# Cross-attention over 128 sequences on one core: the last value transpose behind the value products, the third key evacuation in two halves

## The chip, the cores and the metric

The kernel runs on one NeuronCore of one Trainium2 chip. The metric is the device time of one launch in microseconds (us), as the median of the runs; lower is better. Engines are named as in the profile: PE is TensorE (matmuls), PEld its weight loads, DVE is VectorE, ACT is ScalarE, POOL is GpSimd, SP issues the DMAs.

## The reference

What is computed is a cross-attention with four context segments, each with key and value weights and a softmax of its own, whose results are added:

```python
q = _heads(hidden_states @ to_q_w)                       # x: (128, 128, 320), 20 heads of 16
h_txt = _sdpa(q, _heads(ehs_txt @ to_k_w), _heads(ehs_txt @ to_v_w))              # tokens 0..76
h_obj = _sdpa(q, _heads(ehs_obj @ to_k_object_w), _heads(ehs_obj @ to_v_object_w))  # 77..80
h_oth = _sdpa(q, _heads(ehs_oth @ to_k_others_w), _heads(ehs_oth @ to_v_others_w))  # 81..84
h_ip = _sdpa(q, _heads(ehs_ip @ to_k_ip_w), _heads(ehs_ip @ to_v_ip_w))             # 85..127
out = _merge(h_txt) + _merge(h_obj) + _merge(h_oth) + _merge(h_ip)
out = out @ to_out_w + to_out_b + residual
```

All arrays are float32. There are 128 sequences of 128 queries and 128 context tokens; the context has 512 channels.

## The kernel before, in words

The 128 sequences are worked in 32 **groups** `g` of 4. A group has 5 **units** of 16 (sequence, head) pairs, `UNITS` at line 21 of the program: unit 0 holds heads 0 to 7 and unit 1 heads 8 to 15 of the first two sequences, unit 2 the last four heads of all four, units 3 and 4 are like 0 and 1 for the last two sequences. The program of each engine is a list of 5 **slots** per group (`slot(g, n)`), written out by hand; engines meet only at semaphores. Group 0 and the last three are unrolled, the others run in a hardware loop.

What happens to a unit: PE makes its scores (`scores`, L908 to L922, 16 matmuls on PE); DVE takes maxima and subtracts them (`shift`, L692 and L696); ACT takes the exponentials (L521); DVE sums and inverts (L710, L711, L721); POOL multiplies the probabilities by the inverses (`scale`, L405 and L408); SP copies them in two halves from `probs` to `probs_r` by DMA (`move`, L294); PE transposes them in four quarters (`transpose_p`, L952), each into one of two PSUM banks used in turn (`ring_ps`), and ACT copies each quarter to `pT` (`copy_pT`, L537). A transpose waits until the quarter two before it in the ring has been copied (`wait_ring`). In slot n PE makes the scores of the unit n + 2 and transposes the unit n - 1, counted through the groups. So slot 4 of group g holds scores (g+1, 1), and slot 0 of the next group starts with scores (g+1, 2), that is unit 2, which needs the third key block.

Beside this run the **jobs**, each into one of two other PSUM banks (`job_ps`), in the order `BANKS` (line 50): three query blocks (`query`), five key and value blocks (`context_last` L836, `context_first` L858 and L861), four value transposes (`turn_values`, L905) and four output projections (`project`, L985). A job waits until the one two before it in its bank order has been emptied (`wait_bank`). Keys and values come in 640 rows, as five blocks of 128; the third block ("kv", 2) is half keys (rows 0 to 63) and half values (rows 64 to 127). ACT empties it with four copies of 64 partitions to `k_T[2]` (L493, one for each parity `a` and half) and one to `vT` (`evacuate_values`, L501). `job_emptied` counts the emptied jobs; for the third block it is raised by the copy to `vT` alone.

```python
for k in range(3):
    last = pe.transpose(ps[:, k * P:(k + 1) * P], vT[:, k, i, :], ident[:, :])
last.then_inc(job_filled, 1)
```

These lines of `turn_values(g, i)` give the values of sequence i of the group. ACT copies them into `v_pad` (L476). The last one, i = 3, has the bank of the projection of sequence 3 of the group before, and so waits for `y_made`, which DVE raises when it has added the residual (`add_residual`, L733). It is used by the products `values(g+1, 1, 2)` and `(g+1, 1, 3)` in slot 1 of the next group. The products in slot 4, `values(g, 4, 0)` and `(g, 4, 1)` (L970, 80 matmuls), need the first two value transposes and all of units 0 to 2 in `pT`.

SP's list around this: in slot 0 it loads the next group's context (`load_c`, L257, 1 MB) when the fifth key and value block of the present one is done, then the two halves of unit 0 (L294). POOL's: at the end of slot 4 `x_low` (L394) of the first query channel, after ACT's `x_high` (L515); in slot 0 two `oT_low` (L415), the scaling of unit 0, two more `x_low`; all three `x_low` are needed by `query(g+1, 0)` in slot 1.

Of the kernel before, what the change touches and what calls it, by code (L numbers as in the profile page):

```python
# [15 lines left out]
NB = 4  # L16
# [78 lines left out]
def xattn_kernel(nc: bass.Bass, x, xT, cT, cT_small, wq, wk, wv, wko, wvo, wkt, wvt, wki, wvi, wo, bo, out):  # L95
# [9 lines left out]
    with ExitStack() as stack:  # L105
# [6 lines left out]
        def sem(name):  # L112
            return stack.enter_context(nc.semaphore(name))
# [83 lines left out]
        small_loaded = sem("small_loaded")  # L197
        job_filled = sem("job_filled")
        job_emptied = sem("job_emptied")
        moved = [sem(f"moved{i}") for i in range(2)]  # L200
        res_loaded = [sem(f"res_loaded{i}") for i in range(2)]
        s_filled = sem("s_filled")
# [259 lines left out]
        def _(act):  # L462
            def evacuate(g, job):

                kind, i = job
                ps = job_ps[bank_of(g, job)]
                tokens = ps[:, :].rearrange("p (b t) -> p b t", b=NB)
                act.wait_ge(job_filled, job_count(g, job))
                if kind == "v":

                    if isinstance(g, int) and (g, i) == (0, 0):
                        act.wait_ge(v_pad_cleared, 1)

                    after(act, pv_filled, (g - 1) * NB + i + 1)
                    dst = v_pad[:, i, :, :].rearrange("p (a e) (f d) -> p a (e f) d", e=2, f=2)
                    act.activation(dst[:, :, 0:4:3, :], ps[:, P - CT:3 * P].rearrange("p (a e d) -> p a e d", e=2, d=D),  # L476
                                   ACT.Copy).then_inc(job_emptied, 1)
                elif kind == "q":

                    after(act, s_filled, (g - 1) * NU + (4, 5, 3)[i])  # L480
                    act.activation(q_T[i][:, :], ps[:, 0:(NB * S, NB * S, NB // 2 * S)[i]], ACT.Copy).then_inc(job_emptied, 1)
                elif i < 2:

                    after(act, s_filled, (g - 1) * NU + (4, 5)[i])
                    act.activation(k_T[i][:, 0, :, :], tokens, ACT.Copy, scale=parity[:, 0:1])  # L485
                    act.activation(k_T[i][:, 1, :, :], tokens, ACT.Copy, scale=parity[:, 1:2]).then_inc(job_emptied, 1)
                elif i == 2:

                    after(act, s_filled, (g - 1) * NU + 3)
                    for a in range(2):  # L490
                        for half in range(2):
                            at = half * CT
                            act.activation(k_T[2][at:at + CT, a, :, :], tokens[0:CT, 2 * half:2 * half + 2, :], ACT.Copy,  # L493
                                           scale=parity[0:CT, a:a + 1])
                else:
                    act.activation(vT[:, i - 2, :, :], tokens, ACT.Copy).then_inc(job_emptied, 1)

            def evacuate_values(g):

# [81 lines left out]
                act.activation(w0[0][:, :, m * P:(m + 1) * P], w0_raw[:, :, m * P:(m + 1) * P], ACT.Copy)\  # L581
                   .then_inc(w0_hi_made, 1)
            evacuate(0, ("kv", 1))
            evacuate(0, ("kv", 2))
            evacuate_values(0)
            act.wait_ge(w_o_loaded, 16 * 3)
            act.activation(w_o[0][:, :, :], wo_raw[:, :, :], ACT.Copy).then_inc(wo_hi_made, 1)
# [1 line left out]
            def slot(g, n):  # L589

                if n == 2 and live(g + 1, G):
                    c_high(g + 1, 1)
                nxt, u = unit_of(g, n + 1)
                if live(nxt, G):
                    exponent(nxt, u)
                if n == 0:
                    if live(g, G):
                        evacuate(g, ("kv", 3))
                    copy_pT(g, n, 0)
                    copy_pT(g, n, 1)  # L600
                    if live(g + 1, G) and not (isinstance(g, int) and g == 0):
                        x_high(g + 1, 1)
                        x_high(g + 1, 2)
                    if live(g, G):
                        evacuate(g, ("kv", 4))
                    copy_pT(g, n, 2)
                    copy_pT(g, n, 3)
                if n == 1:
                    if live(g - 1, G):
                        copy_oT(g - 1, n, 2)  # L610
                        copy_oT(g - 1, n, 3)
                    if live(g + 1, G):
                        evacuate(g + 1, ("q", 0))
                    copy_pT(g, n, 0)
                    if live(g, G):
                        evacuate(g, ("v", 0))
                    copy_pT(g, n, 1)
                    if live(g + 1, G):
                        c_high(g + 1, 0)
                    copy_pT(g, n, 2)  # L620
                    if live(g, G):
                        evacuate(g, ("v", 1))
                    copy_pT(g, n, 3)
                if n == 2:
                    if live(g - 1, G):
                        oT_high(g - 1, 2)
                    if live(g + 1, G):
                        evacuate(g + 1, ("q", 1))
                    copy_pT(g, n, 0)
                    if live(g - 1, G):  # L630
                        oT_high(g - 1, 3)
                    copy_pT(g, n, 1)
                    if live(g + 1, G):
                        evacuate(g + 1, ("kv", 0))
                    copy_pT(g, n, 2)
                    copy_pT(g, n, 3)
                if n == 3:
                    if live(g + 1, G):
                        evacuate(g + 1, ("q", 2))
                    copy_pT(g, n, 0)  # L640
                    if live(g + 1, G):
                        evacuate(g + 1, ("kv", 1))
                    copy_pT(g, n, 1)
                    copy_pT(g, n, 2)
                    if live(g, G):
                        evacuate(g, ("v", 2))
                    copy_pT(g, n, 3)
                    if live(g, G):
                        evacuate(g, ("v", 3))
                if n == 4:  # L650
                    if live(g, G):
                        copy_oT(g, n, 0)
                        copy_oT(g, n, 1)
                    copy_pT(g, n, 0)
                    if live(g, G):
                        oT_high(g, 0)
                        oT_high(g, 1)
                    if live(g + 1, G):
                        evacuate(g + 1, ("kv", 2))
                    copy_pT(g, n, 1)  # L660
                    if live(g + 1, G):
                        evacuate_values(g + 1)
                    copy_pT(g, n, 2)
                    copy_pT(g, n, 3)
                    if live(g + 2, G):
                        x_high(g + 2, 0)
# [114 lines left out]
        def _(pe):  # L781
# [126 lines left out]
            def scores(g, u):  # L908

                m, pair = UNITS[u]  # L910
                if u < 3:

                    pe.wait_ge(job_emptied, job_count(g, ("kv", m)))

                after(pe, shifted, g * NU + u)
                for s in range(2):
                    b = s if pair is None else 2 * pair + s
                    for j in range(NRG):
                        rows = slice(j * RG, (j + 1) * RG)
                        last = pe.matmul(s_rows[:, j, s, :, :], q_T[m][rows, b * S:(b + 1) * S], k_T[m][rows, :, b, :],  # L920
                                         start=True, stop=True)
                last.then_inc(s_filled, 1)  # L922
# [87 lines left out]
            def slot(g, n):  # L1010
# [42 lines left out]
                if n == 3:  # L1053
                    if live(g + 1, G):
                        query(g + 1, 2)
                        context_last(g + 1, 1)
                    transpose_p(g, n, 0)
                    if live(g + 1, G):
                        context_first(g + 1, 1)
                    transpose_p(g, n, 1)  # L1060
                    project(g, 3)
                    transpose_p(g, n, 2)
                    if live(g, G):
                        turn_values(g, 2)
                    transpose_p(g, n, 3)
                    if live(g, G):
                        turn_values(g, 3)
                if n == 4:
                    values(g, n, 0)
                    values(g, n, 1)  # L1070
                    if live(g + 1, G):
                        context_last(g + 1, 2)
                    transpose_p(g, n, 0)
                    if live(g + 1, G):
                        context_first(g + 1, 2)
                    transpose_p(g, n, 1)
                    if live(g + 1, G):
                        context_last(g + 1, 3)
                    transpose_p(g, n, 2)
                    transpose_p(g, n, 3)  # L1080
# [36 lines left out]
```

## Time and profile before

| what | value |
|---|---|
| median of 3 runs | 1577.02 us (1576.48 to 1578.32) |
| profiled execution, its own time | 1577.81 us |
| its span, first to last instruction | 1576.0 us |
| mean granted TensorE clock | 0.994 of full speed |
| PE / PEld busy | 1507.0 us (96%) / 1332.9 us (85%) |
| DVE, ACT, POOL busy | 1282.5 us (81%), 1145.8 us (73%), 981.0 us (62%) |
| DMA | 282.30 MB, 179 GB/s |
| chain that ended last | PE 74%, DVE 9%, issue 9%, ACT 5%, DMA 2% |

The profile is of one execution. Busy times are sums over all instructions of an engine; matmuls are pipelined, so start times of consecutive PE rows tell more than their durations. The chain is followed back from the last instruction through whatever released each step.

### The profile page before, as it was taken

The numbers are of one execution on the slowest core, as the hardware profiler recorded it, in microseconds if no ns is written. First come the engines' busy times: TensorE is split into PE (matmuls) and PEld (weight loads), VectorE is DVE, ScalarE is ACT, GpSimd is POOL, SyncE is SP. The second block draws the span as 40 slices with busy tenths as digits, with TensorE's granted clock in tenths as the row PEclk, the third lists the DMA queues.
The fourth block names the chain that finished last, engine by engine and source line by source line (L and its number), as shares of the span: only waits on it lengthen the run. The fifth ranks groups of instructions, "written<-read, shape, count | busy, mean of one in ns | idle before, by whom it ended". The sixth has DMA issues, their size and how long they took to land.

```text
span 1576.0 us, 44937 instructions
## 1 busy us (share of the span) xinstructions
PE 1507.0 (96%) x16248; PEld 1332.9 (85%) x16248; DVE 1282.5 (81%) x1744; ACT 1145.8 (73%) x1926; POOL 981.0 (62%) x779
## 2 busy tenths in 40 slices
PE   7989999999999999999999999999999999999996
PEld 3578888888888888888888888888888888888886
DVE  2588888888888888888888888888888888888883
ACT  2277777777777777777777777777777777777773
POOL 1356765656765665766665666565676566576644
PEclk9999999999999999999999999999999999999997
DMA  7245545445544445544544554544554444554443
GB/s 278 83 173 190 198 164 194 177 155 202 201 166 175 187 156 204 188 181 160 200 164 183 188 193 163 199 171 160 202 198 164 180 182 154 207 192 181 162 163 128
DMA packets 106592, 282.30 MB, mean 179 GB/s; under 512 B 11393, under 2 KB 56898, under 8 KB 102466
## 3 DMA queue, kind: packets, MB, share of 16 engines
q1 hardware_dynamic: 106562, 281.88, 48.0%
q8 instruction: 21, 0.34, 0.1%
q14 instruction: 9, 0.07, 0.0%
HBM read 90.56 MB, written 23.51 MB: 72 GB/s over the span
## 4 chain that ended last, share of the span: by engine, by line
PE 74%; DVE 9%; issue 9%; ACT 5%; DMA 2%; SPq 0%; POOL 0%; DVEq 0%; ACTq 0%
PE job_ps L858 14%; PE s_ps L920 11%; PE ring_ps L970 9%; PE job_ps L985 9%; PE ring_ps L952 8%; PE job_ps L836 8%; PE job_ps L889 6%; DVE l_seg L710 4%; PE job_ps L905 2%; PE ring_ps L795 2%; ACT k_T L493 2%; DVE probs L692 2%; PE job_ps L892 2%; ACT pT L537 1%; PE job_ps L861 1%
## 5 line engine op out<-in xcount | busy, mean ns | idle before, releaser
L405 POOL TENSOR_TENSOR probs<-probs,rl 128x1232 f32<-128x1232 f32 x320 | 579.4, 1835 | 137.1 <-DVE rl L721 137.1
L678 DVE TENSOR_REDUCE m_seg<-s_ps 128x16 f32<-128x1232 f32 x320 | 355.6, 1154 | 211.5 <-PE s_ps L920 211.5
L537 ACT ACTIVATE pT<-ring_ps 128x512 f32<-128x512 f32 x640 | 379.9, 600 | 168.2 <-PE ring_ps L952 162.3
L952 PE MATMUL ring_ps<-ident_r,probs_r 128*128 128x128 f32 x2560 | 331.5, 253 | 33.8 <-ACT pT L537 25.1
L692 DVE TENSOR_TENSOR probs<-s_ps,m_seg 128x1232 f32<-128x1232 f32 x320 | 353.6, 1147 | 0.0
L710 DVE TENSOR_REDUCE l_seg<-probs 128x16 f32<-128x1232 f32 x320 | 352.2, 1142 | 0.0
L952 PEld LDWEIGHTS ring_ps<-ident_r,probs_r 128*128 128x128 f32 x2560 | 288.6, 146 | 51.5 <-ACT pT L537 36.0
L521 ACT ACTIVATE probs<-probs 128x2048 f32<-128x2048 f32 x160 | 305.7, 1910 | 1.0 <-DVE probs L696 1.0
L858 PE MATMUL job_ps<-c,w 128*128 128x312 f32 x1860 | 304.8, 313 | 0.5 <-POOL c L386 0.5
L394 POOL TENSOR_TENSOR x_lo<-x_raw,x_hi 128x512 fp32r<-128x512 f32 x93 | 118.7, 1291 | 286.4 <-ACT x_hi L515 286.4
L858 PEld LDWEIGHTS job_ps<-c,w 128*128 128x128 f32 x1860 | 269.2, 188 | 11.0 <-issue 10.3
L836 PE MATMUL job_ps<-c_in,w 128*128 128x172 f32 x1280 | 225.9, 319 | 0.0
L836 PEld LDWEIGHTS job_ps<-c_in,w 128*128 128x128 f32 x1280 | 188.0, 189 | 20.0 <-issue 20.0
L985 PE MATMUL job_ps<-w_o,oT 128*128 128x320 f32 x1152 | 202.9, 321 | 0.6 <-DVE y_all L733 0.6
L920 PE MATMUL s_ps<-k_T,q_T 32*128 32x256 f32 x2560 | 183.3, 400 | 8.1 <-ACT vT L501 4.5
L985 PEld LDWEIGHTS job_ps<-w_o,oT 128*128 128x128 f32 x1152 | 172.5, 191 | 2.2 <-DVE y_all L733 0.8
L415 POOL TENSOR_TENSOR oT<-oT_raw,oT 128x384 fp32r<-128x384 f32 x128 | 127.5, 1009 | 49.5 <-ACT oT L562 49.5
L970 PEld LDWEIGHTS ring_ps<-pT,v_pad 128*32 128x32 f32 x5120 | 137.8, 111 | 22.3 <-ACT pT L537 12.0
L970 PE MATMUL ring_ps<-pT,v_pad 128*32 128x128 f32 x5120 | 155.1, 276 | 1.4 <-ACT pT L537 1.4
L386 POOL TENSOR_TENSOR c<-c_in,c 128x624 fp32r<-128x624 f32 x62 | 87.7, 1415 | 84.7 <-ACT c L507 84.7
L920 PEld LDWEIGHTS s_ps<-k_T,q_T 32*128 32x128 f32 x2560 | 116.0, 184 | 28.0 <-issue 13.6
L485 ACT ACTIVATE k_T<-job_ps,parity 128x512 f32<-128x512 f32 x64 | 44.2, 691 | 95.4 <-PE job_ps L861 95.4
(67 smaller groups left out, 1550.8 us busy)
## 6 DMA issues: line engine op xcount, KB each, us to landing
probs_r<-probs SPq DMA_DIRECT2D x320, 512.0 KB, 2.9
c_in<-in_cT SPq DMA_DIRECT2D x32, 1024.0 KB, 5.4
x_raw<-in_xT SPq DMA_DIRECT2D x32, 768.0 KB, 4.4
x_res<-in_x SPq DMA_DIRECT2D x128, 160.0 KB, 2.9
out<-y_all SPq DMA_DIRECT2D x128, 160.0 KB, 3.1
small<-small_scratch SPq DMA_DIRECT2D x31, 80.0 KB, 5.1
small_scratch<-pT SPq DMA_DIRECT2D x1, 2400.0 KB, 10.5
c_few<-in_cT_small SPq DMA_DIRECT2D x1, 768.0 KB, 6.2
```

The source lines that it names most:

```text
L405: pool.tensor_tensor(pr[:, :, a:e], pr[:, :, a:e], r[:, :, s:s + 1].broadcast_to((P, UH, e - a)), ALU.mult)
L521: act.activation(pr, pr, ACT.Exp, scale=SCALE).then_inc(exp_done, 1)
L537: act.activation(pT[:, h:h + QH, :], ring[:, :].rearrange("p (h s) -> p h s", h=QH), ACT.Copy)\
L678: dve.tensor_reduce(m_seg[:, :, k:k + 1], s_heads[:, :, a:e], axis=AX.X, op=ALU.max).then_inc(max_reduced, 1)
L692: dve.tensor_tensor(pr[:, :, a:e], s_heads[:, :, a:e], m_seg[:, :, k:k + 1].broadcast_to((P, UH, e - a)), ALU.subtract)
L710: dve.tensor_reduce(l_seg[:, :, s:s + 1], pr[:, :, a:e], axis=AX.X, op=ALU.add)
L836: pe.matmul(dst[:, :, a:e], w3[:, k, i * P:(i + 1) * P], c_in[:, k, :, a:e], start=(k == 0), stop=(k == CK - 1))
L858: pe.matmul(dst[:, :, 0:W0], w0[a][:, k, m], c0[c][:, k, :, :], start=(k == 0 and (a, c) == (0, 0)), stop=(k == CK - 1 and (a, c) == (1, 0)))
L920: last = pe.matmul(s_rows[:, j, s, :, :], q_T[m][rows, b * S:(b + 1) * S], k_T[m][rows, :, b, :], start=True, stop=True)
L952: last = pe.transpose(ring_ps[at % 2][:, k * S:(k + 1) * S].bitcast(fp32r), probs_r[:, q * QH + k, :], ident_r[:, :])
L970: last = pe.matmul(ring_ps[at % 2][a * VW:(a + 1) * VW, k * S:(k + 1) * S], v_pad[:, b, h, :], pT[:, buf * UH + i, :], start=(e == 0), sto ...
L985: last = pe.matmul(ps[:, 0:C], oT[a][:, s % 2, k, :], w_o[c][:, k, :], start=(k == 0 and (a, c) == (0, 0)), stop=(k == 2 and (a, c) == (1, ...
```

## The change

The fourth value transpose and its evacuation by ACT leave the end of slot 3: PE now does the transpose after the products of slot 4, ACT the copy after the two copies of those products. The four key copies of the third block become two calls of two, one before `copy_pT(g, 4, 1)` and one after it; each call raises a new semaphore `k2_made`, and the scores of unit 2 wait for both calls of their group in place of `job_emptied`.

```diff
+        k2_made = sem("k2_made")
...
-                elif i == 2:
-
-                    after(act, s_filled, (g - 1) * NU + 3)
-                    for a in range(2):
-                        for half in range(2):
-                            at = half * CT
-                            act.activation(k_T[2][at:at + CT, a, :, :], tokens[0:CT, 2 * half:2 * half + 2, :], ACT.Copy,
-                                           scale=parity[0:CT, a:a + 1])
...
+            def evacuate_third(g, a):
+
+                job = ("kv", 2)
+                tokens = job_ps[bank_of(g, job)][:, :].rearrange("p (b t) -> p b t", b=NB)
+                if a == 0:
+                    act.wait_ge(job_filled, job_count(g, job))
+
+                    after(act, s_filled, (g - 1) * NU + 3)
+                for half in range(2):
+                    at = half * CT
+                    last = act.activation(k_T[2][at:at + CT, a, :, :], tokens[0:CT, 2 * half:2 * half + 2, :], ACT.Copy,
+                                          scale=parity[0:CT, a:a + 1])
+                last.then_inc(k2_made, 1)
...
-            evacuate(0, ("kv", 2))
+            for a in range(2):
+                evacuate_third(0, a)
...
                     copy_pT(g, n, 3)
-                    if live(g, G):
-                        evacuate(g, ("v", 3))
                 if n == 4:
                     if live(g, G):
                         copy_oT(g, n, 0)
                         copy_oT(g, n, 1)
+                        evacuate(g, ("v", 3))
                     copy_pT(g, n, 0)
                     if live(g, G):
                         oT_high(g, 0)
                         oT_high(g, 1)
                     if live(g + 1, G):
-                        evacuate(g + 1, ("kv", 2))
+                        evacuate_third(g + 1, 0)
                     copy_pT(g, n, 1)
                     if live(g + 1, G):
+                        evacuate_third(g + 1, 1)
                         evacuate_values(g + 1)
...
-                if u < 3:
+                if u < 2:
 
                     pe.wait_ge(job_emptied, job_count(g, ("kv", m)))
+                elif u == 2:
+                    pe.wait_ge(k2_made, 2 * g + 2)
...
                     transpose_p(g, n, 3)
-                    if live(g, G):
-                        turn_values(g, 3)
                 if n == 4:
                     values(g, n, 0)
                     values(g, n, 1)
+                    if live(g, G):
+                        turn_values(g, 3)
                     if live(g + 1, G):
                         context_last(g + 1, 2)
```

The order of instructions on **PE**, from the end of slot 3 into slot 4 of an unrolled group, before (L985 is the projection of sequence 3, L952 a quarter of probabilities, L905 a value transpose, L920 scores, L970 products, L836 the third key and value block):

```order
L985 MATMUL job_ps<-w_o,oT 128x320 x9
L952 MATMUL ring_ps<-ident_r,probs_r 128x128 x4
L905 MATMUL job_ps<-ident,vT 128x128 x3
L952 MATMUL ring_ps<-ident_r,probs_r 128x128 x4
L905 MATMUL job_ps<-ident,vT 128x128 x3
L920 MATMUL s_ps<-k_T,q_T 128x256 x8
L970 MATMUL ring_ps<-pT,v_pad 32x128 x40
L836 MATMUL job_ps<-c_in,w 128x4x43 x4
```

The same stretch of PE in the changed program, whose line numbers are higher by 8 to 10:

```order
L995 MATMUL job_ps<-w_o,oT 128x320 x9
L962 MATMUL ring_ps<-ident_r,probs_r 128x128 x4
L913 MATMUL job_ps<-ident,vT 128x128 x3
L962 MATMUL ring_ps<-ident_r,probs_r 128x128 x4
L930 MATMUL s_ps<-k_T,q_T 128x256 x8
L980 MATMUL ring_ps<-pT,v_pad 32x128 x40
L913 MATMUL job_ps<-ident,vT 128x128 x3
L844 MATMUL job_ps<-c_in,w 128x4x43 x4
```

The second value transpose of the stretch has moved from ahead of the scores to behind the products.

The order on **ACT** in slot 4 of the same group, before (L521 exponentials, L548 and L551 copies of the products, L562 their high part, L493 the third key block, L537 a quarter of `pT`, L501 the third block's values):

```order
L476 ACTIVATE v_pad<-job_ps 128x10x2x16
L521 ACTIVATE probs<-probs 128x2048
L548 ACTIVATE oT_raw<-ring_ps 128x256
L551 ACTIVATE oT_raw<-ring_ps 64x128 x2
L548 ACTIVATE oT_raw<-ring_ps 128x256
L537 ACTIVATE pT<-ring_ps 128x512
L562 ACTIVATE oT<-oT_raw 128x384 x2
L493 ACTIVATE k_T<-job_ps,parity 64x256 x4
L537 ACTIVATE pT<-ring_ps 128x512
L501 ACTIVATE vT<-job_ps 64x512
```

And in the changed program:

```order
L528 ACTIVATE probs<-probs 128x2048
L555 ACTIVATE oT_raw<-ring_ps 128x256
L558 ACTIVATE oT_raw<-ring_ps 64x128 x2
L555 ACTIVATE oT_raw<-ring_ps 128x256
L477 ACTIVATE v_pad<-job_ps 128x10x2x16
L544 ACTIVATE pT<-ring_ps 128x512
L569 ACTIVATE oT<-oT_raw 128x384 x2
L501 ACTIVATE k_T<-job_ps,parity 64x256 x2
L544 ACTIVATE pT<-ring_ps 128x512
L501 ACTIVATE k_T<-job_ps,parity 64x256 x2
L508 ACTIVATE vT<-job_ps 64x512
```

The copy to `v_pad` has gone behind the copies of the products, and one `pT` copy now stands between the two pairs of key copies. No instruction is added or dropped on PE, ACT, DVE, POOL or SP.

## Rows read from the trace of the kernel before

**Rows 1.** The page, busy time of each engine over the span.

```profile
PE 1507.0 (96%) x16248; PEld 1332.9 (85%) x16248; DVE 1282.5 (81%) x1744; ACT 1145.8 (73%) x1926; POOL 981.0 (62%) x779
```

**Rows 2.** Waits, whole span: who waited for whom, total us, times, longest us.

```profile
PE ring_ps L952 <- ACT pT L537: 25.1, 34, 1.5
...
PE job_ps L905 <- DVE y_all L733: 11.4, 30, 0.4
...
PE s_ps L920 <- ACT vT L501: 4.5, 28, 0.2
```

**Rows 3.** Timeline of PE, slots 3 and 4: start, length, row, idle before it.

```profile
803.42 0.54 PE L952 MATMUL ring_ps<-ident_r,probs_r 128*128 128x128 f32 x4
804.34 0.55 PE L905 MATMUL job_ps<-ident,vT 128*128 128x128 f32 x3 [0.38 <-DVE y_all L733]
804.81 1.15 PE L920 MATMUL s_ps<-k_T,q_T 32*128 32x256 f32 x16
805.89 2.39 PE L970 MATMUL ring_ps<-pT,v_pad 128*32 128x128 f32 x80
808.21 1.44 PE L836 MATMUL job_ps<-c_in,w 128*128 128x172 f32 x8
...
811.72 0.52 PE L952 MATMUL ring_ps<-ident_r,probs_r 128*128 128x128 f32 x4
...
813.20 0.57 PE L952 MATMUL ring_ps<-ident_r,probs_r 128*128 128x128 f32 x4
814.50 0.53 PE L952 MATMUL ring_ps<-ident_r,probs_r 128*128 128x128 f32 x4 [0.73 <-ACT pT L537]
815.19 1.15 PE L920 MATMUL s_ps<-k_T,q_T 32*128 32x256 f32 x16 [0.16 <-ACT vT L501]
```

**Rows 4.** Timeline of ACT over the same two slots.

```profile
804.17 0.60 ACT L537 ACTIVATE pT<-ring_ps 128x512 f32<-128x512 f32 x1
...
809.97 0.60 ACT L537 ACTIVATE pT<-ring_ps 128x512 f32<-128x512 f32 x1 [1.24 <-PE ring_ps L952]
...
811.92 1.91 ACT L493 ACTIVATE k_T<-job_ps,parity 64x256 f32<-64x256 f32 x4 [0.52 <-PE job_ps L861]
813.85 0.60 ACT L537 ACTIVATE pT<-ring_ps 128x512 f32<-128x512 f32 x1
814.47 0.59 ACT L501 ACTIVATE vT<-job_ps 64x512 f32<-64x512 f32 x1
```

**Rows 5.** Timeline of PE in slot 1 of the next group.

```profile
827.57 0.50 PE L889 MATMUL job_ps<-x_hi,w_q 128*128 128x512 f32 x1
...
829.53 0.46 PE L952 MATMUL ring_ps<-ident_r,probs_r 128*128 128x128 f32 x4
...
832.25 0.52 PE L905 MATMUL job_ps<-ident,vT 128*128 128x128 f32 x3
832.52 0.54 PE L952 MATMUL ring_ps<-ident_r,probs_r 128*128 128x128 f32 x4
832.99 1.15 PE L920 MATMUL s_ps<-k_T,q_T 32*128 32x256 f32 x16
```

**Rows 6.** Timeline of POOL in slot 0: first and last row of one unbroken stretch.

```profile
816.77 1.30 POOL L394 TENSOR_TENSOR x_lo<-x_raw,x_hi 128x512 fp32r<-128x512 f32 x1 [8.73 <-ACT x_hi L515]
...
823.93 2.53 POOL L394 TENSOR_TENSOR x_lo<-x_raw,x_hi 128x512 fp32r<-128x512 f32 x2
```

**Rows 7.** Timeline of SP: the context load, and the two halves of unit 0.

```profile
822.39 0.33 SPq L257 DMA_DIRECT2D c_in<-in_cT  x1
...
824.11 1.13 SPq L294 DMA_DIRECT2D probs_r<-probs  x2
```

**Rows 8.** DMA issues of that stretch (the load, then the first half): us to landing.

```profile
c_in<-in_cT SPq DMA_DIRECT2D x1, 1024.0 KB, 5.4
...
probs_r<-probs SPq DMA_DIRECT2D x1, 512.0 KB, 5.2
```

**Rows 9.** All 320 issues of line L294 over the span.

```profile
DMA to landing us min/median/max: 2.9/2.9/7.0
```

## The prediction

> **What bounds the kernel now.** I read the busy times first, then the waits of PE, then the timeline of one group in the middle of the span. PE is busy for 96% of the span, DVE for 81%, ACT for 73%, POOL for 62% [rows 1]. Over most of a group the start of each PE row follows from the row before it, with no wait. Of DVE's work the waits of PE name the residual alone [rows 2]. The places where PE stands still are few and regular. Three concern this change [rows 2]: 30 waits of a value transpose for DVE's `y_all` (11.4 us, 0.38 each), 34 waits of a probability transpose for ACT's copy to `pT` (25.1 us), 28 waits of the scores for ACT's copy to `vT` (4.5 us, 0.16 each). The timeline shows them once per group: 0.38 us at 804.34, 0.73 us at 814.50, 0.16 us at 815.19 [rows 3]. 31 groups have the last two (group 0's blocks are made in the prologue, outside the slots); 31 times 0.73 is 22.6 of the 25.1 us. A microsecond saved there reaches the end only if nothing behind it is nearly late, so I looked for that as well.
>
> **First edit: the value transpose goes behind the products.** Before, from the last quarter of slot 3 to the third key block: 803.42 to 804.34 is 0.92 with the wait in it, then 0.47 for the value transpose up to the scores, 1.08 for the scores, 2.32 for the products, so 4.79 us up to 808.21 [rows 3]. After, the scores follow the quarter directly. In slot 1 the same pair, quarter then scores with a value transpose ahead, takes 832.99 - 832.52 = 0.47 [rows 5]. Scores and products keep 1.08 and 2.32. The value transpose now stands between products and key block. Its cost there is unseen: 0.27 if what follows starts as early as a quarter does (832.25 to 832.52, rows 5), 0.47 if as late as the scores do [rows 3]. I take 0.37, the middle, since the key block is another kind of matmul but needs no change to 32-row tiles. New stretch: 0.47 + 1.08 + 2.32 + 0.37 = 4.24, a gain of 0.55 per group. Its bounds are 0.65 (with 0.27) and 0.38 (the wait alone, if every other start keeps its distance). It applies 30 times: 16.5 us, bounds 11.4 to 19.5.
>
> What it could uncover: the products need the last `pT` quarter, whose copy ends at 804.77 [rows 4]. They would start at 803.42 + 0.47 + 1.08 = 804.97, so 0.20 is left; nothing. The residual, done just before 804.34, is needed 3 us later than now: covered. ACT's copy to `v_pad`, about 0.4 us, goes into the 1.24 us in which ACT waited for the next quarter [rows 4], and behind it the key copies still have the 0.52 us of idle time ahead of them: covered. If both gaps were gone, it would cost its 0.4 on the key copies.
>
> In the last group no residual delays the transpose, and the moved work lies between the products and a quarter that PE wants at once: I charge 0.4 us once.
>
> **Second edit: the key copies in two pairs.** All is set by ACT from 811.92 on, when the block is there [rows 4]. Before: four copies, 0.48 each up to 813.85; the `pT` copy, which frees the bank for the last quarter at 814.50; 0.62 later the copy to `vT`, done at 815.06; the scores 0.13 later [rows 3, 4]. After: two copies to 812.88, the `pT` copy to 813.48 (its quarter, at 811.72 + 0.52, is done before that [rows 3]), two copies from 813.50 to 814.45, then the scores at 814.45 + 0.13 = 814.58. The copy to `vT` leaves the path. The last quarter, wanted at most 0.47 after 813.20, that is by 813.67, finds its bank free at 813.48, so the 0.73 wait goes. Quarter and scores would be ready at 813.67 + 0.47 = 814.14, so PE now waits some 0.45 for `k2_made`: the old wait is not all won, part of it moves to the scores. Gain 815.19 - 814.58 = 0.61 per group, 31 times: 18.9 us. Bounds: the step from `pT` copy to the next may be 0.50 as at other places where ACT rows overlap (gain 0.73, 22.6 us), or passing from 128 to 64 partitions and back costs 0.12 more (0.49, 15.2 us).
>
> **What is late next.** ACT's work from 811.92 has the same length, so POOL's stretch from 816.77 on, released by `x_hi`, stays where it is while PE comes 0.61 earlier. Two users of it:
> - `x_lo` is complete at 823.93 + 2.53 = 826.46 [rows 6]; the query block that needs it starts at 827.57 [rows 5], then 826.96. 0.5 left; nothing.
> - The first half of unit 0 is issued at 824.11 and lands 5.2 us later, at 829.31, for a quarter that starts at 829.53 [rows 5, 7, 8]. It leaves 0.22 and would be 0.4 late if its landing stayed. But 5.2 is far over the median of 2.9 for this transfer [rows 9]: it lies behind the 1 MB context load, issued at 822.39 and landed at 827.79 [rows 7, 8]. That load is released by PE, so it comes 0.61 earlier too, and what waits behind it gains up to as much. Bounds for the give-back: 0 and 0.4 (0.6 if the weights want it before the matmul) per group. I take 0.05, near the lower end, since the landing follows the load's by 1.5 us: 1.5 us in all.
>
> The Trainium skill bears on this ("DMA: Bandwidth & Descriptors", Queues, rings and completion order): descriptors of one ring are consumed in order, and both transfers here are on SP's. By that rule the half moves with the load in full and the give-back is 0; the trace agrees as far as it goes, the landings at 827.79 and 829.31 being in order of issue.
>
> **The sum.** 16.5 + 18.9 - 0.4 - 1.5 = 33.5 us. Against the profiled execution's own 1577.81 that is 1544.3; the median of the runs is 0.8 lower, and from it the forecast is **1543.5 us**. I call it the same if it is within 0.2%, 3.2 us, which is about what a measurement of this kernel can tell from no change.
>
> **The rivals.**
> - *The landing stays with POOL.* The half of unit 0 lands 5.2 us after its issue whatever the load does, and PE waits 0.4 to 0.6 in slot 1 of each group. For it: issue is tied to POOL and ACT, and only 0.22 is left. Against: the 2.9 median, and the order of landings. Time: 1543.5 + 30 x 0.4 - 1.5 = 1554, to 1560. Chance 0.15.
> - *One edit gives nothing.* Either the products wait for the last `pT` copy by all that the scores gained (0.20 us is a thin margin if weight loads want it earlier), or the key copies lose in switching what they gain. Time: 1577.0 - 16.5 = 1560.5, or 1577.0 - 18.9 = 1558. Against: both stretches were laid out from rows with something to spare. Chance 0.07.
> - *No change.* The scores waited in truth for something else than `vT` and `pT`, so the new semaphore renames a wait and the transpose costs behind the products what its wait cost. 1577. Both releases are within 0.05 to 0.13 us of the waiting rows, which speaks against it. Chance 0.02.
> - *Slower.* The earlier load and the half of unit 0 collide with more behind them (output and residual transfers of the same queue), and the half takes the 7.0 us that is the longest in the profile [rows 9]. It would land at 831.1 for a quarter wanted at 828.9: 2.2 us lost per group against 1.16 won, 30 times 1.04, 1577 + 31 = 1608. It decides at a landing of about 6 us (824.11 + 6 is 828.9 + 1.16). Against: the median 2.9, and 5.2 with the load in front already. Chance 0.04.
> - The forecast's own case has 0.72.
>
> **How the numbers follow.** Within the forecast's case the bounds give gains of 11.4 + 15.2 - 0.4 - 1.5 = 24.7 to 19.5 + 22.6 - 0.4 = 41.7, so 1535 to 1552; both ends at once are unlikely, 1538 is enough below. Above, the range takes in most of the first rival: 1556. Faster by over 0.2%: 0.72 + 0.15 + 0.07 = 0.94. Same: 0.02. Slower: 0.04.
>
> **What the changed profile would show.** Right: no wait of L913 for `y_all`; the pair quarter to scores at the end of slot 3 at about 0.47 us; the wait of the last quarter of slot 4 for `pT` gone; a new wait of L930 (scores) for the key copies, about 0.45 us, 31 times or so; scores of unit 2 starting 2.66 us after the key copies in place of 3.27; L962 in slot 1 waiting for a DMA hardly at all. Wrong: a wait of L980 (products) for `pT`, of L962 for `probs_r` every group, or of L897 (the query block) for `x_lo`; ACT copies of the third block that start later after the key block is done than now; a value transpose that takes over 0.5 us behind the products.

## The result, and the profile after

| | before | changed |
|---|---|---|
| median, us | 1577.67 (1576.48 to 1578.44, 4 runs) | 1537.97 (1536.11 to 1538.51, 4 runs) |
| ratio, 95% interval | | 0.9747 (0.9730 to 0.9764) |
| span of the profiled execution, us | 1576.0 | 1535.8 |

The kernel became 39.7 us faster, 2.5%. The forecast was 1543.5 us with a range of 1538.0 to 1556.0: the way was right, the gain of 33.5 us was 6.2 us too small, and the time lies just below the range.

The page of the changed kernel, busy time of each engine and the chain that ended last (compare [rows 1]):

```profile
PE 1494.5 (97%) x16248; PEld 1332.0 (87%) x16248; DVE 1282.9 (84%) x1744; ACT 1139.7 (74%) x1926; POOL 980.4 (64%) x779
...
PE 90%; ACT 4%; issue 2%; DMA 2%; POOL 1%; SPq 1%; DVE 0%; ACTq 0%
```

The work is the same, the span is shorter. DVE had 9% of the chain and has none now: the path no longer runs through the residual.

The waits of PE in the changed kernel, whole span (compare [rows 2]):

```profile
PE s_ps L930 <- ACT k_T L501: 10.5, 31, 0.4
...
PE ring_ps L962 <- ACT pT L544: 4.3, 4, 1.7
```

The 30 waits for `y_all` are gone, and so are 30 of the 34 for a `pT` copy; the new wait for the key copies comes 31 times, as foretold, but with 0.34 and not 0.45 us.

The timeline of PE, end of slot 3 and slot 4 of one group (compare [rows 3]):

```profile
829.24 0.54 PE L962 MATMUL ring_ps<-ident_r,probs_r 128*128 128x128 f32 x4
829.70 1.15 PE L930 MATMUL s_ps<-k_T,q_T 32*128 32x256 f32 x16
830.78 2.39 PE L980 MATMUL ring_ps<-pT,v_pad 128*32 128x128 f32 x80
833.10 0.55 PE L913 MATMUL job_ps<-ident,vT 128*128 128x128 f32 x3
833.48 1.33 PE L844 MATMUL job_ps<-c_in,w 128*128 128x172 f32 x8
834.53 0.57 PE L962 MATMUL ring_ps<-ident_r,probs_r 128*128 128x128 f32 x4
...
837.25 1.40 PE L844 MATMUL job_ps<-c_in,w 128*128 128x172 f32 x8
838.37 0.92 PE L962 MATMUL ring_ps<-ident_r,probs_r 128*128 128x128 f32 x8
839.63 1.15 PE L930 MATMUL s_ps<-k_T,q_T 32*128 32x256 f32 x16 [0.34 <-ACT k_T L501]
```

And ACT over the end of it (compare [rows 4]):

```profile
837.09 0.95 ACT L501 ACTIVATE k_T<-job_ps,parity 64x256 f32<-64x256 f32 x2 [0.52 <-PE job_ps L869]
838.07 0.60 ACT L544 ACTIVATE pT<-ring_ps 128x512 f32<-128x512 f32 x1
838.56 0.94 ACT L501 ACTIVATE k_T<-job_ps,parity 64x256 f32<-64x256 f32 x2
839.52 0.59 ACT L508 ACTIVATE vT<-job_ps 64x512 f32<-64x512 f32 x1
```

The two quarters at 838.37 run as one row of eight: nothing lies between them. Scores now start 2.54 us after the first key copy, against 3.27 before. The scores of unit 1 come at 784.27 and 829.70, 45.43 us apart; the same place before (804.81 and 851.63) gives 46.82. From the scores of unit 2 of group 1 to those of group 31, 30 groups, it is 1404.36 us before (112.75 to 1517.11) and 1363.89 now (112.39 to 1476.28): 40.5 us less. With 0.36 gained ahead of it and 0.65 lost behind it this is the 40.2 us between the spans.

That is 1.35 per group on average, less than the 1.39 of a group in the middle. Over half of the missing 1.2 us is one wait in the last but one group, for the first half of unit 0, that the groups before it don't have:

```profile
1445.31 0.51 PE L962 MATMUL ring_ps<-ident_r,probs_r 128*128 128x128 f32 x4 [0.68 <-DMA probs_r<-probs]
```

That half landed 5.5 us after its issue at 1439.62, against 4.7 in the middle of the span.

### The profile page after: what moved, and what is told of

Its sections match the earlier page's. It is cut to its first block, busy times and chain, and to the rows that moved or that the text cites. A ratio compares the mean times of both kernels' runs of the same rounds, so it can differ in the third digit from the quotient of the medians.

```text
span 1535.8 us, 44965 instructions
## 1 busy us (share of the span) xinstructions
PE 1494.5 (97%) x16248; PEld 1332.0 (87%) x16248; DVE 1282.9 (84%) x1744; ACT 1139.7 (74%) x1926; POOL 980.4 (64%) x779
## 4 chain that ended last, share of the span: by engine, by line
PE 90%; ACT 4%; issue 2%; DMA 2%; POOL 1%; SPq 1%; DVE 0%; ACTq 0%
PE job_ps L866 18%; PE job_ps L995 12%; PE s_ps L930 11%; PE ring_ps L962 11%; PE job_ps L844 10%; PE ring_ps L980 10%; PE job_ps L897 6%; PE job_ps L913 3%; PE job_ps L883 3%; PE ring_ps L803 2%; ACT k_T L501 2%; PE job_ps L900 2%; ACT pT L544 1%; PE job_ps L869 1%; DMA probs_r<-probs 1%
## 5 line engine op out<-in xcount | busy, mean ns | idle before, releaser
L962 PE MATMUL ring_ps<-ident_r,probs_r 128*128 128x128 f32 x2560 | 325.1, 253 | 12.5 <-DMA probs_r<-probs 8.1
L844 PE MATMUL job_ps<-c_in,w 128*128 128x172 f32 x1280 | 222.7, 317 | 0.0
L930 PE MATMUL s_ps<-k_T,q_T 32*128 32x256 f32 x2560 | 183.9, 401 | 13.8 <-ACT k_T L501 10.5
```

Of the source, the lines that this page charges most:

```text
L844: pe.matmul(dst[:, :, a:e], w3[:, k, i * P:(i + 1) * P], c_in[:, k, :, a:e], start=(k == 0), stop=(k == CK - 1))
L962: last = pe.transpose(ring_ps[at % 2][:, k * S:(k + 1) * S].bitcast(fp32r), probs_r[:, q * QH + k, :], ident_r[:, :])
```

## The experiments

All are measured against the kernel before, which was run again beside them on the same chip each time and took 1577.1 to 1577.5 us there; each edit is made on the kernel that is named.

**Each edit by itself.** `e1_transpose_only` is the kernel before with only this:

```diff
                     transpose_p(g, n, 3)
-                    if live(g, G):
-                        turn_values(g, 3)
                 if n == 4:
                     values(g, n, 0)
                     values(g, n, 1)
+                    if live(g, G):
+                        turn_values(g, 3)
```

and the same move of `evacuate(g, ("v", 3))` on ACT.

> The first edit alone: value transpose and its evacuation behind the products, key copies as before. Theory A (each edit gives what its own stretch shows in the changed kernel, 0.66 us per group here: 0.55 up to the start of the key block and 0.11 because the key block then runs from 0.38 after the transpose to its next quarter in 1.05 in place of 1.16): period of a group 46.82 - 0.66 = 46.16 us, total about 1577.7 - 30 x 0.66 + 0.6 = 1558.5. Theory B (the 0.11 belongs to the two edits together, or the edits overlap): period 46.27 or longer, total 1562 or more; if the gain of 39.7 us was nearly all from here, below 1550.

Measured: 1559.74 us (1554.71 to 1560.60), ratio 0.9880 (0.9861 to 0.9899), 17.5 us less. Scores of unit 1 at 794.04 and 840.20: a period of 46.16, as theory A had it. The total is 1.2 above its 1558.5 and 2.3 below the 1562 of theory B: A.

`e2_keys_only` is the changed kernel with that move taken back.

> The second edit alone: key copies in two pairs around the pT copy, scores of unit 2 wait for the new semaphore; the value transpose stays ahead of the scores. Theory A: 0.73 us per group, because the step from the pT copy to the next key copy is 0.50 and not 0.62: scores start 2.54 us after the first key copy in place of 3.27, total 1577.7 - 31 x 0.73 = 1555. Theory B (0.61 as predicted, the rest is from an overlap with the other edit): 2.66 us and 1559. In both, the value transpose still waits 0.38 for the residual, 30 times.

Measured: 1555.29 us (1554.34 to 1556.19), ratio 0.9864 (0.9848 to 0.9881), 22.0 us less, with the wait for the residual still there 30 times. Its key copies start at 800.95, the scores of unit 2 at 803.48: 2.53 us, theory A. The two edits by themselves give 17.5 and 22.0 us, 39.5 of the 39.7: they add up.

**The halves of the second edit.** `e3_semaphore_only` and `e4_split_only` both start from `e2_keys_only`:

```diff
# e3
                         evacuate_third(g + 1, 0)
+                        evacuate_third(g + 1, 1)
                     copy_pT(g, n, 1)
                     if live(g + 1, G):
-                        evacuate_third(g + 1, 1)
                         evacuate_values(g + 1)
# e4
-                if u < 2:
+                if u < 3:

                     pe.wait_ge(job_emptied, job_count(g, ("kv", m)))
-                elif u == 2:
-                    pe.wait_ge(k2_made, 2 * g + 2)
```

> Only the semaphore: all four key copies, then the pT copy, as before, but the scores of unit 2 wait for the key copies and not for vT. The last quarter still waits 0.73 us for the pT copy and starts 2.58 us after the first key copy; the scores follow it by 0.39 to 0.47. Theory A: scores at 2.97 to 3.05 in place of 3.27, a gain of 0.22 to 0.30 per group, total 1568.5 to 1571. Theory B (the wait named vT was spurious): no gain, 1577.5.

> Only the split: two key copies, pT copy, two key copies, vT, and the scores of unit 2 wait for vT (job_emptied) as before. Theory A: the last quarter no longer waits, but the scores start 0.60 + 0.13 after the start of vT, at 2.43 + 0.73 = 3.16 after the first key copy in place of 3.27: 0.11 per group, total 1574.3; a wait of the scores for vT of about 1.0 us takes the place of the 0.73. So neither half alone gives a third of the pair's 0.73, and together more than their sum. Theory B (the pT wait is what matters): most of the gain, 1560 or below.

Measured: e3 1573.71 us, ratio 0.9979 (0.9969 to 0.9989), 3.6 us less; e4 1573.50 us, ratio 0.9978 (0.9967 to 0.9989), 3.8 us less. PE's rows at the place, first e3, then e4:

```profile
813.46 0.54 PE L963 MATMUL ring_ps<-ident_r,probs_r 128*128 128x128 f32 x4 [0.76 <-ACT pT L544]
814.02 0.71 PE L931 MATMUL s_ps<-k_T,q_T 32*128 32x256 f32 x8
```

```profile
811.13 0.91 PE L961 MATMUL ring_ps<-ident_r,probs_r 128*128 128x128 f32 x8
813.01 0.71 PE L929 MATMUL s_ps<-k_T,q_T 32*128 32x256 f32 x8 [0.97 <-ACT vT L508]
```

e4 did what theory A said: the quarter's wait is gone and a wait of 0.97 for `vT` has come in its place. e3 gained 3.6 us where I expected 6.7 or more: I let the scores follow a quarter that had waited by 0.39 to 0.47, which is what they do behind one that ran on; they took 0.56. Neither theory had that number. It isn't a price of the wait alone: quarter and scores stand at the end of one group and the start of the next, and in the 27 places where the hardware loop jumps back between them the step is 0.56 or more, in the other four (into group 1 and into the last three) it is 0.47, though the quarter waited there too. So the 0.1 goes with the loop's jump behind a stalled quarter; why stays open. Together the halves give 22 us, apart 3.6 and 3.8: both waits hung on the same row of ACT copies, one behind the other, and taking one away only bared the next.

**Why the key block ran faster.** `e5_transpose_later` moves `turn_values(g, 3)` in the changed kernel once more, from ahead of `context_last(g + 1, 2)` to behind `transpose_p(g, n, 0)`, and ACT's copy behind `copy_pT(g, n, 0)`.

> The changed kernel with the fourth value transpose one step further on: behind the first quarter of slot 4, ahead of the second part of the third key block; ACT's copy to v_pad goes behind the pT copy of that quarter. Theory A (the unforeseen 0.11 us comes from where the value transpose stands: between the 32-column products and the key block it takes up a start-up cost that the key block otherwise pays): key block to next quarter 1.16 again in place of 1.05, the value transpose costs 0.27 to 0.35 where it now stands in place of 0.38. Period 45.44 + 0.11 - 0.03 to 0.11 = 45.44 to 45.52, total 1538 to 1540.5. Theory B (the key block is faster for another reason, as less traffic beside it): 1.05 stays, period 45.33 to 45.41, total 1534.5 to 1537.

Measured: 1535.72 us (1534.26 to 1539.19), ratio 0.9736 (0.9720 to 0.9752), not to be told from the changed kernel's. PE at the place:

```profile
834.46 1.43 PE L845 MATMUL job_ps<-c_in,w 128*128 128x172 f32 x8
835.62 0.58 PE L963 MATMUL ring_ps<-ident_r,probs_r 128*128 128x128 f32 x4
836.03 0.52 PE L914 MATMUL job_ps<-ident,vT 128*128 128x128 f32 x3
836.30 1.97 PE L867 MATMUL job_ps<-c,w 128*128 128x312 f32 x12
```

The key block, directly behind the products again, takes 1.16 to the next quarter; the value transpose takes 0.27 where it stands now. These rows are theory A's, and they speak against a key block that is faster for another reason. The period of 45.42 (scores of unit 1 at 831.07 and 876.49) lies between what the two theories gave, and the total in theory B's range. What is shown is the sum: the value transpose costs 0.27 net in either place, since from the start of the products to the quarter behind the key block it was 3.48 before (805.89 to 809.37) and is 3.75 in the changed kernel (830.78 to 834.53).

That the 0.11 is a start-up cost of whoever comes first behind the products is not shown. A key block of the same size behind a quarter takes 1.12 (837.25 to 838.37), so 0.04 of its 1.16 can be put down to the products. And in the last group of the changed kernel, where a quarter follows the value transpose in place of the key block, the transpose takes 0.30 behind the products, not 0.38:

```profile
1511.60 0.55 PE L913 MATMUL job_ps<-ident,vT 128*128 128x128 f32 x3
1511.90 0.88 PE L962 MATMUL ring_ps<-ident_r,probs_r 128*128 128x128 f32 x8
```

The other 0.07 or 0.08 belongs to the pair of value transpose and key block: the block starts that much later behind the transpose and is that much shorter.

**Where the 0.12 us of the key copies came from.** A `pT` copy was followed by `vT` after 0.62 us [rows 4], by a key copy after 0.50. `e10_upper_half_first` and `e11_upper_half_first_before` change only the order of the two halves in one call, on the changed kernel:

```diff
-                for half in range(2):
+                for half in ((0, 1), (1, 0))[a]:   # e10
+                for half in ((1, 0), (0, 1))[a]:   # e11
```

> The changed kernel, with the two key copies of the second call in the other order: first the one to partitions 64 to 127, then the one to 0 to 63. Theory A (a copy that writes from partition 64 on doesn't overlap the copy ahead of it: that is why vT followed the pT copy by 0.62 us before, and a key copy follows it by 0.50 now): the step becomes 0.60 to 0.62, scores of unit 2 start 2.65 us after the first key copy in place of 2.54, total 1538 + 31 x 0.11 = 1541.5. Theory B (it is something else about vT, as its size or that it has no scale): the step stays 0.50, total 1538.

> The changed kernel, with the two key copies of the first call in the other order (64 to 127, then 0 to 63), the second call as it is. Theory A (an ACT copy overlaps the one ahead of it by 0.1 us only where it starts at the same partition as that one, reading and writing; the step in e10_upper_half_first came from that): the pT copy now follows a copy to partition 0 and starts 0.86 us after the first key copy in place of 0.98; the key copies behind it are unchanged at 0.50; the scores of unit 2 start at 2.43 in place of 2.54. Total 1538 - 31 x 0.11 = 1534.6. Theory B (64-partition copies overlap nothing that follows them, whatever their partitions): the pT copy stays at 0.98, total 1538.

ACT's rows, first e10, then e11:

```profile
793.31 0.95 ACT L501 ACTIVATE k_T<-job_ps,parity 64x256 f32<-64x256 f32 x2 [0.52 <-PE job_ps L869]
794.28 0.60 ACT L544 ACTIVATE pT<-ring_ps 128x512 f32<-128x512 f32 x1
794.91 0.95 ACT L501 ACTIVATE k_T<-job_ps,parity 64x256 f32<-64x256 f32 x2
```

```profile
788.01 0.95 ACT L501 ACTIVATE k_T<-job_ps,parity 64x256 f32<-64x256 f32 x2 [0.52 <-PE job_ps L869]
788.86 0.58 ACT L544 ACTIVATE pT<-ring_ps 128x512 f32<-128x512 f32 x1
789.34 0.94 ACT L501 ACTIVATE k_T<-job_ps,parity 64x256 f32<-64x256 f32 x2
```

e10: the step behind the `pT` copy is 0.63, scores 2.68 us after the first key copy, 1541.23 us (1540.33 to 1542.19), ratio 0.9767 (0.9751 to 0.9783). e11: the `pT` copy comes 0.85 after the first key copy and not 0.98, scores at 2.39, 1532.48 us (1531.01 to 1534.04), ratio 0.9720 (0.9704 to 0.9736). Theory A both times: an ACT copy that starts at the partition of the one ahead overlaps it and starts some 0.12 us earlier than one that starts elsewhere. All four key copies read from partition 0 on, so in these two runs it is the partition written to that matters. e11's total is 2 us below its forecast; its period of 45.33 (scores of unit 2 at 790.40 and 835.73) is 0.11 below that of the changed kernel and accounts for 3.4 of the 5.5 us, the rest lies within the spread of the runs.

The Trainium skill has this, as a model, for VectorE ("VectorE: DVE Perf Modes", Two Vector instructions with no wait between them): an instruction whose input or output starts in another group of 32 partitions than that of the one before it is held until the earlier ones have finished. ACT's rows of e10 and e11 follow the same pattern.

**What holds the half of unit 0.** `e7_load_behind_moves` issues SP's `load_c(g + 1)` and `load_small(g + 1)` behind `move(g, 0, 0)` and `move(g, 0, 1)`.

> The changed kernel, with SP's 1 MB context load and the small one issued behind the two halves of unit 0 and not ahead of them. Theory A (the first half lands late because it stands behind the load in the same queue): it lands 2.9 to 3.2 us after its issue in place of 4.7, the load itself 5 to 6 us after its own, later, issue; total unchanged within 2 us (1536 to 1540), since the quarter was in time already, unless ACT's high part of the context now waits for the load. Theory B (the landing is long for another reason, such as other transfers or the place in slot 0): it stays at 4.5 or more.

Measured: 1541.01 us (1538.58 to 1545.46), ratio 0.9777 (0.9755 to 0.9800). DMA issues of one group, first half and load:

```profile
probs_r<-probs SPq DMA_DIRECT2D x1, 512.0 KB, 2.9
...
c_in<-in_cT SPq DMA_DIRECT2D x1, 1024.0 KB, 6.5
```

The half lands after 2.9 us in place of 4.7: it was the load ahead of it, theory A. Whether by its place in the queue or by the traffic of both at once, this run doesn't separate. It isn't the only thing either: in the last two groups that load a context, the half took 5.1 and 4.9 us with the load behind it. The load took 6.5, more than I gave it, and ACT waited for it, 0.88 us in the group looked at, without that PE's waits changed in the middle of the span. The total came out 1 us over theory A's 1536 to 1540. The span is 3.1 us longer than the changed kernel's; 1.0 of it lies in the first of the 30 periods of unit 2 and 0.5 in the last (46.61 and 46.69 us against 45.64 and 46.15), and the cause stays open.

**The end of the kernel.** `e8_last_group_early` keeps the value transpose in slot 3 for `g == G - 1` alone.

> The changed kernel, but in the last group alone the fourth value transpose and its evacuation stay at the end of slot 3, as before. Theory A: the changed kernel's tail from the last group's products to the end is 0.6 us longer than the old one because ACT's copy to v_pad stands ahead of the first pT copy there; here the stretch from the start of these products to the end of the span is 26.1 us again and not 26.5, total lower by 0.3 to 0.6 us, which the totals can't show but the trace can. Theory B: the tail differs for another reason and stays at 26.5.

Measured: 1537.14 us (1535.17 to 1538.60), ratio 0.9744 (0.9728 to 0.9760). From the last group's slot 4 products to the second quarter that waits for a copy it takes 5.00 us before (1549.87 to 1554.87), 5.20 in the changed kernel (1509.27 to 1514.47), 5.01 in e8 (1511.28 to 1516.29). So 0.20 of the 0.65 us is the moved copy. The whole stretch I had named can't be read: here it is 25.5 us, below both, as later rows in it ran faster. Another 0.24 lies ahead of the products, from the quarters that waited for a DMA to the products: 5.57 before (1544.30 to 1549.87) at a granted clock of 0.69, 5.81 in the changed kernel (1503.46 to 1509.27) at 0.62, after PE had waited 3.89 and 4.59 us. The e8 kernel takes 6.13 there (1505.15 to 1511.28) at 0.50. So this part seems to go with the clock, which no run here varied by itself; the last 0.2 stays open.

**Further.** After the change PE still waits 0.34 us a group for the key copies. `e6_block_before_scores` gives it other work:

```diff
                 nxt, u = unit_of(g, n + 2)
+                if n == 0 and live(g, G):
+                    context_first(g, 3)
                 if live(nxt, G):
                     scores(nxt, u)
                 if n == 0:
-                    if live(g, G):
-                        context_first(g, 3)
```

> The changed kernel with one more edit: in slot 0, the second part of the fourth key and value block (12 + 1 jobs, 2.0 us) goes ahead of the scores of unit 2. Theory A (PE's remaining wait of 0.34 us for the key copies is still all on the path): the wait is gone, period 45.44 - 0.34 = 45.10, total 1538 - 31 x 0.34 = 1527.5; DVE gets the scores of unit 2 some 1.6 us later, and had 2.18 us of idle ahead of them plus 2.8 us of room before the next scores need its result. Theory B (DVE or what follows it becomes the bound: the scores of unit 3 wait for the shift of unit 2): a new wait of the scores for DVE, in the worst case 0.5 us or more, total 1538 to 1543.

Measured: 1532.45 us (1531.32 to 1535.02), ratio 0.9722 (0.9706 to 0.9738), 5.5 us below the changed kernel where A had 10.5 and B none. PE's waits:

```profile
PE job_ps L897 <- DVE y_all L741: 3.6, 23, 0.2
```

The wait for the key copies is gone; DVE, later by 1.6 us, now delivers the residual of sequence 1 too late for the query block behind it in the same bank, which starts 1.30 and not 1.08 after the scores. Both theories had a part of it; neither had named that place. `e9_block_first_residual_early` adds:

```diff
                     sum_up(g, n)
+                if n == 2 and live(g - 1, G):
+                    add_residual(g - 1, n - 1)
+                if live(g, G):
                     invert(g, n)
-                if n > 0 and live(g - 1, G):
+                if n > 0 and n != 2 and live(g - 1, G):
                     add_residual(g - 1, n - 1)
```

> e6_block_before_scores with one more edit on DVE: in slot 2, the addition of the residual of sequence 1 goes ahead of the reciprocals in place of behind them. In e6 the query block in slot 2 starts 1.30 us after the scores in place of 1.08, as it waits for that addition (3.6 us of waits, 23 times). Theory A (that wait is all that stands behind the missing part of e6): the query block follows the scores by 1.08 again, period 45.30 - 0.22 = 45.08 us, total 1532.5 - 6 = 1526.5; the reciprocals come 0.4 us later, which POOL, busy with two low parts at that time, doesn't notice. Theory B (DVE is late as a whole, and another wait for it takes the place): a wait of the scores or of a value transpose for DVE or POOL of about the same length, total 1530 to 1534.

Measured: **1525.83 us** (1523.78 to 1529.13), ratio 0.9678 (0.9662 to 0.9694). PE in slots 1 and 2:

```profile
850.31 1.15 PE L933 MATMUL s_ps<-k_T,q_T 32*128 32x256 f32 x16
...
851.39 0.50 PE L900 MATMUL job_ps<-x_hi,w_q 128*128 128x512 f32 x1
```

Query 1.08 behind the scores, no wait on DVE at this place, period 45.07: theory A. It is the fastest of the kernels tried, 51.6 us below the one before. The order of halves of e11 would bring it nothing by this reading, since PE no longer waits for the key copies there; the two weren't run together.

## Why the prediction was right or wrong

- **What bounds the kernel:** PE, with three regular stalls a group. Right; the edits shortened the group by what they took from PE's row, and each did so by itself (e1, e2).
- **First edit:** forecast 0.55 us per group, 0.66 in the trace. The steps that I laid out came out almost to the hundredth: quarter to scores 0.46 (0.47), scores 1.08, products 2.32, value transpose 0.38 (0.37). The term that failed is the key block, which the sum held at nothing by ending at its start, as if it had a fixed length: it got shorter by 0.11. Net, the value transpose cost 0.27 between the products and the quarter, the lower of my two prices, in this place and in the one of e5; 0.66 is the upper bound of 0.65 to a hundredth.
- **Second edit:** forecast 0.61, 0.73 in the trace: exactly the upper bound. I had both prices for the step behind the `pT` copy, 0.50 and 0.62, and took the one seen behind this very copy. But there the follower was `vT`, on partitions 64 to 127, and the new one starts at partition 0, as all those that take 0.50 (e10, e11). The term that failed is this step, 0.62 for a measured 0.50. That PE would wait for the new semaphore was right; 0.34 in place of 0.45.
- **What is late next:** no give-back in the groups of the loop. The first half of unit 0 landed 4.7 us after its issue in place of 5.2, at 808.4, for a quarter that started at 808.52; the load ahead of it had moved with PE. Of the 1.5 us that I charged, 0.68 came, all of it in one group near the end. The rule of ring order gave 0, which is what the groups of the loop show; e7 shows that it is the load that holds the half there.
- **The end:** 0.65 us lost where 0.4 was charged.
- **The sum:** 30 times 0.66 and 31 times 0.73 are 42.4 us in place of the 35.4 of the forecast, 7 us more. The spans show 40.2: of the 42.4, 0.65 went at the end and 0.68 in the one late half, and the rest, about 0.9, in the first groups and the last. These are mis-sized terms of the right mechanism. What failed beyond that is the range: I had bounds that reach to 1535 and cut them at 1538, with "both ends at once are unlikely". They were two prices, each with a physical reason, not two draws, and nothing in the rows made their upper ends unlikely together.
- **The rivals:** none came. The halves of the second edit show how near "one edit gives nothing" was for half a change: the split or the semaphore alone gave a sixth of the pair.

## What to carry to other kernels

Two waits on one engine that hang on the same stretch of another engine's work must be shortened together: the first alone turns into the second (3.6 and 3.8 us apart, 22 together). When an instruction moves, follow the sum to a point that is surely the same in both orders, behind the neighbours on both sides, and take the step between two instructions from a pair whose partitions match and not from one with the same first member. A bound that has a reason stays in the range whole.

## What the runs showed of the hardware that was not expected

- In the runs here an ACT copy overlapped the one ahead of it only where it started at the same partition, and then came about 0.12 us sooner: `pT` copy to a copy at partition 0 in 0.50 us, to one at 64 in 0.62 or 0.63; behind a pair of key copies 64-then-0 the next copy started at 0.85, behind 0-then-64 at 0.98.
- The step from one group of matmuls to the next depends on both neighbours: the same key block took 1.16 us behind the 32-column products, 1.12 behind a quarter and 1.05 behind a value transpose, and a value transpose 0.27 behind a quarter, 0.30 between products and a quarter and 0.38 between products and the key block.
- Scores behind a quarter that had to wait followed it by 0.56 us where the hardware loop jumps back between the two, and by 0.47 where it doesn't (e3).
- A 512 KB copy issued 1.7 to 2.3 us behind a 1 MB load on SP's queue landed 5.2 us after its issue before and 4.7 in the changed kernel in a middle group, 2.9 when issued ahead of it (e7), but 5.1 and 4.9 ahead of it in two unrolled groups near the end.
